# A two-layer routed-expert block with attention between: a reordered prologue, a written-out tail ahead of layer 2, and one wait for four quarter loads

## The chip, the cores and the metric

The kernel runs on one core of a Trainium2 chip. The metric is device time of one execution in microseconds (us). TensorE is called PE, VectorE DVE, ScalarE ACT, GpSimd POOL, and SyncE, which issues most transfers, SP.

## What is computed

```python
x = x + 0.5 * ffn(layernorm(x))        # 4096 tokens of 256, 8 experts, 2 chosen per token
x = x + attn(layernorm(x))
x = x + 0.5 * ffn(layernorm(x))        # the same weights again

def ffn(xf):
    probs = softmax(xf @ Wg);  top_vals, top_idx = top_k(probs, 2)
    loc = running count of each (choice, token) within its expert; keep = loc < 1280
    gates = top_vals * keep, divided by their sum
    hid = inp[e] @ W_in[e];  a, g = split(hid);  out_e = (gelu(a) * g) @ W_out[e]
    return sum over the two choices of gates * out_e[expert, loc]

def attn(x):
    g = gelu(x @ keys.T)                # 1024 keys
    return (g / norm(g) * sqrt(1024)) @ values
```

Everything is float32. Products with full precision are made from two halves, high and low (HI, LO), of each operand, in three products.

## The kernel before

The 4096 tokens are 32 tiles of 128, taken in 8 chunks of 4 tiles (CH = 8, CT = 4). Each engine has one stream of instructions, written by hand, and semaphores order the streams; no planner moves anything. Five stages follow one another.

**Prologue.** For each chunk r: `norm_first` (DVE: statistics of the layernorm), `power_b` (POOL: reciprocal square root), `norm_b` (ACT: normalised rows into one of four slots of `xn`, XN = 4), a store of that slot to DRAM by SP (`store_xn`), transposes by PE (`xn_transposes`, two halves kt), copies by ACT (`xnT_copy`), the router's product by PE (`router_logits`), then on DVE `route_choose` (best two experts, one-hot, running count), on PE `place` (sums across partitions), on DVE `route_place` and `mark` (one-hot rows of the places), on ACT `code_partitions`, on PE `marks` (scatter by a product), on DVE `add_table`. PE also transposes the keys behind chunk 2; POOL splits the attention's values into halves (L500, L501) and the first expert's weights in four quarters (`split`, L363); ACT rounds the high halves (`weights_hi`, L790). `norm_b(r)` for r of 4 and more waits until the store of chunk r - 4 has left its slot.

After the last chunk `route_rows` makes the row lists (`rows_in`, L1003), `gates` the gates. POOL copies ten columns of `rows_in` into `cur_in` and gathers the first four chunks of slots by indirect DMAs (`load_slots`, L385, eight of them).

**Layer 1 and layer 2** (`experts`): four pairs of experts, each expert five chunks of 256 slots, four steps in each chunk. A step is twelve products on PE (L602), gelu on ACT, product and split on DVE (L1069 to L1073), six products on PE (L615). During a chunk ACT and DVE split one quarter of the next expert's weights (`weights_hi`, `split_weights` L1048); in the second half of the last pair there is none to split. SP loads a quarter when the split of the same quarter of the expert before has freed the buffer. POOL gathers slots and earlier sums and stores results; DVE adds a chunk's result when its sums have landed (L1088). The gates go to DRAM (`store_gates`), are fetched by slot (`load_gates`) and also written behind the stored rows (`add_gates`), and the POOL loop waits for that write.

**Attention** runs 64 steps (c, st), eight per chunk: `scores(n)` and `values(n - 3)` on PE, gelu, rounding and squares on ACT, `ring` and statistics on DVE, sums of squares on POOL (L517). The routing of layer 2 for chunk c - 2 is threaded into the steps of chunk c. **Tail**: the loop runs three further rounds of c without scores, in which what is left (values of step 63, sums of squares, attention added to x, routing of the last two chunks, called 14 and 15 below, and four splits of expert 0's weights on POOL) keeps the places it has in the loop.

Of the kernel before, what the change touches and what calls it, by code (L numbers as in the profile page):

```python
# [52 lines left out]
MARK_COLS = K * CT * (P + 3 * ST_ALL)  # L53
EPS = 1e-5
HI, LO = 0, 1
# [4 lines left out]
def macaron_kernel(nc, x_in, key_in, val_in, wg_in, w_in, w_out, out):  # L60
# [15 lines left out]
    with ExitStack() as ctx:  # L76
# [45 lines left out]
        stats = sb("stats", [P, 3, CT, 6])  # L122
        mv = sb("mv", [P, 3, CT, 2])
        var = sb("var", [P, 4, CT])
        rstd = sb("rstd", [P, 4, CT])
        neg_mean = sb("neg_mean", [P, 3, CT])
        shift = sb("shift", [P, 3, CT])
# [70 lines left out]
        keyT_psum, keyT_hi, keyT_ready, val_ready = sem("keyT_psum"), sem("keyT_hi"), sem("keyT_ready"), sem("val_ready")  # L198
# [18 lines left out]
        def lna_bank(c, kt):  # L217

            return bank[4] if c == 0 and kt == 1 else TP

# [8 lines left out]
        def _(sp):  # L229
# [33 lines left out]
            def experts(layer):  # L263
                load_weights(1, PIECES * layer * E)
# [44 lines left out]
        def _(pool):  # L309
# [42 lines left out]
            def power_b(r):  # L352
                power_shift(1 + r % 2, r, varb_ready, rstdb_ready)

            def power_norm(c):
                power(3, c, msq_ready, norm_ready)
# [9 lines left out]
            def experts(layer):  # L366
# [8 lines left out]
                def copy_mask(b, e):  # L375
# [3 lines left out]
                    nc.gpsimd.tensor_copy(cur_mask[:, b, :, :], choice_mask[:, cols, :]).then_inc(cur_ready, 1)  # L379

# [111 lines left out]
            for c in range(CH):  # L492
                if c + 3 < CH:
                    power_b(c + 3)
                if c < 4:
                    if c == 0:
                        pool.wait_ge(val_loaded, 32)
                    st = slice(c * (ST // 4), (c + 1) * (ST // 4))
                    raw = val_raw[c // 2][:, c % 2 * (ST // 4):(c % 2 + 1) * (ST // 4), :]
                    link(nc.gpsimd.tensor_copy(val[:, HI, st, :], raw))  # L500
                    nc.gpsimd.tensor_tensor(val[:, LO, st, :], raw, val[:, HI, st, :].bitcast(F32), ALU.subtract).then_inc(val_ready, 1)  # L501
                else:
                    split(0, 0, c - 4)
            pool.wait_ge(val_ready, 4)
# [5 lines left out]
            for c in range(CH + 3):  # L510
# [21 lines left out]
        def _(pe):  # L532
# [109 lines left out]
            for c in range(CH):  # L642
                if c >= 1:
                    pe.wait_ge(marks_ready, c)
# [598 lines left out]
```

## Time and profile before

| what | us |
|---|---|
| median of 3 runs | 1129.76 (1128.05 to 1131.62) |
| the profiled execution | 1129.71 |
| its span, first to last instruction | 1127.6 |
| PE busy | 1024.2 (91%) |
| DVE busy | 783.8 (70%) |
| POOL busy | 669.8 (59%) |
| ACT busy | 412.3 (37%) |

The span is what the views show; 2.1 us of the profiled execution lie outside it. A time such as 87.13 is a start, in us from the beginning of the span. Busy shares are means over stages; the stages before layer 1 and between the attention and layer 2 are far from them.

### The profile page before, as it was taken

The numbers are of one execution on the slowest core, as the hardware profiler recorded it, in microseconds if no ns is written. First come the engines' busy times: TensorE is split into PE (matmuls) and PEld (weight loads), VectorE is DVE, ScalarE is ACT, GpSimd is POOL, SyncE is SP. The second block draws the span as 40 slices with busy tenths as digits, with TensorE's granted clock in tenths as the row PEclk, the third lists the DMA queues.
The fourth block names the chain that finished last, engine by engine and source line by source line (L and its number), as shares of the span: only waits on it lengthen the run. The fifth ranks groups of instructions, "written<-read, shape, count | busy, mean of one in ns | idle before, by whom it ended". The sixth has DMA issues, their size and how long they took to land. (4 is left out here: it accounts for less than half of the span.)

```text
span 1127.6 us, 22685 instructions
## 1 busy us (share of the span) xinstructions
PE 1024.2 (91%) x7922; PEld 992.5 (88%) x7922; DVE 783.8 (70%) x2350; ACT 412.3 (37%) x826; POOL 669.8 (59%) x698
## 2 busy tenths in 40 slices
PE   3865999999999999679999999459999999999996
PEld 3765999999899999669998889449999999999996
DVE  3996777677677786545566665666777787777764
ACT  3632322222222222166777776322222322222221
POOL 4425677676676776435444444346777776777764
PEclk9956999999999999889999999659999999999998
DMA  9424334333343322150111111134343243432220
GB/s 361 142 78 97 112 113 117 99 106 115 102 113 102 109 70 82 62 193 20 38 39 38 39 38 39 56 96 92 114 123 102 77 126 112 130 92 75 64 66 22
DMA packets 73734, 106.24 MB, mean 94 GB/s; under 512 B 21918, under 2 KB 54690, under 8 KB 73584
## 3 DMA queue, kind: packets, MB, share of 16 engines
q0 software_dynamic: 23680, 56.62, 17.9%
q1 hardware_dynamic: 49968, 48.45, 13.8%
q8 instruction: 57, 0.93, 0.3%
q14 instruction: 29, 0.24, 0.1%
HBM read 81.98 MB, written 37.95 MB: 106 GB/s over the span
## 5 line engine op out<-in xcount | busy, mean ns | idle before, releaser
L602 PE MATMUL bank<-xT,w_hl 128*128 128x256 f32 x3840 | 522.7, 286 | 6.5 <-issue 3.7
L602 PEld LDWEIGHTS bank<-xT,w_hl 128*128 128x128 f32 x3840 | 486.2, 193 | 7.7 <-issue 4.1
L808 ACT ACTIVATE act<-bank 128x256 f32<-128x256 f32 x320 | 122.9, 384 | 534.5 <-PE bank L602 534.5
L615 PE MATMUL bank<-w_hl,m_ring 128*128 128x256 f32 x1920 | 283.4, 283 | 4.6 <-DVE m_ring L1073 2.6
L615 PEld LDWEIGHTS bank<-w_hl,m_ring 128*128 128x128 f32 x1920 | 253.2, 192 | 6.2 <-DVE m_ring L1073 3.6
L1069 DVE TENSOR_TENSOR act<-act,bank 128x256 f32<-128x256 f32 x320 | 133.8, 418 | 148.7 <-ACT act L808 148.1
L385 POOL DMA_INDIRECT slots<-normed_tokens,cur_in x160 | 162.1, 1013 | 72.0 <-issue 32.6
L1073 DVE TENSOR_TENSOR m_ring<-act,m_ring 128x256 fp32r<-128x256 f32 x320 | 137.1, 428 | 10.9
L517 POOL TENSOR_TENSOR sqsum<-sqsum,sq 128x512 f32<-128x512 f32 x56 | 72.5, 1296 | 110.2 <-ACT sq L877 110.0
L410 POOL DMA_INDIRECT token_sums<-slots,cur_out x80 | 86.0, 1075 | 46.7 <-issue 23.7
L1071 DVE CAST m_ring<-act 128x256 fp32r<-128x256 f32 x320 | 103.2, 322 | 11.0
L410 POOL DMA_INDIRECT out_x<-slots,cur_out x80 | 84.7, 1059 | 39.3 <-issue 21.2
L1185 DVE TENSOR_TENSOR w_hl<-act,w_hl 128x512 fp32r<-128x512 f32 x64 | 48.7, 761 | 83.5 <-ACT w_hl L868 83.5
L401 POOL DMA_INDIRECT slots<-out_x,cur_out x80 | 83.6, 1045 | 35.8 <-issue 24.1
L702 PEld LDWEIGHTS bank<-val,w_hl 128*128 128x128 f32 x768 | 100.3, 191 | 5.0
L401 POOL DMA_INDIRECT slots<-token_sums,cur_out x80 | 84.1, 1051 | 33.2 <-issue 25.0
L691 PE MATMUL bank<-w_hl,keyT 128*128 128x512 f32 x384 | 102.6, 404 | 0.7 <-ACT w_hl L852 0.7
L702 PE MATMUL bank<-val,w_hl 128*128 128x256 f32 x768 | 101.9, 283 | 0.0
L1088 DVE SCALAR_TENSOR_TENSOR slots<-bank,slot_gate,slots 128x256 f32<-128x256 f32 x160 | 69.5, 475 | 24.5 <-DMA slots<-out_x,cur_out 9.3
L691 PEld LDWEIGHTS bank<-w_hl,keyT 128*128 128x128 f32 x384 | 69.3, 192 | 13.0 <-ACT w_hl L852 1.1
L340 POOL TENSOR_TENSOR rstd<-var,neg_half 128x4 f32<-128x4 f32 x32 | 33.3, 1041 | 58.3 <-DVE var L915 51.5
L584 PE MATMUL bank<-ident,slots 128*128 128x128 f32 x320 | 49.8, 280 | 14.3 <-DMA slots<-normed_tokens,cur_in 7.6
(135 smaller groups left out, 990.5 us busy)
## 6 DMA issues: line engine op xcount, KB each, us to landing
normed_tokens<-xn SPq DMA_DIRECT2D x16, 516.0 KB, 3.7
w_raw<-in_L_ffn_W_in SPq DMA_DIRECT2D x32, 256.0 KB, 3.1
w_raw<-in_L_ffn_W_in SPq DMA_DIRECT2D x16, 384.0 KB, 3.1
w_raw<-in_L_ffn_W_out SPq DMA_DIRECT2D x16, 384.0 KB, 3.4
x<-in_L_attn_inputs SPq DMA_DIRECT2D x8, 512.0 KB, 7.6
out_x<-x SPq DMA_DIRECT2D x8, 512.0 KB, 2.9
x<-token_sums SPq DMA_DIRECT2D x7, 512.0 KB, 7.3
slots<-normed_tokens,cur_in POOLq DMA_INDIRECT x160, 3.5
```

What stands on the lines that cost most here:

```text
L385: nc.gpsimd.indirect_dma_start(out=slot_in[q % IN_BUFS][:, s, :], out_offset=None, in_=xnorm, in_offset=bass.IndirectOffsetOnAxis(ap=cur_i ...
L401: nc.gpsimd.indirect_dma_start(out=sum_rows[q % 2][:, s, :], out_offset=None, in_=sums[layer], in_offset=bass.IndirectOffsetOnAxis(ap=cur_ ...
L410: nc.gpsimd.indirect_dma_start(out=sums[layer], out_offset=bass.IndirectOffsetOnAxis(ap=cur_out[:, q // CPE, n:n + 1], axis=0), in_=sum_ro ...
L517: nc.gpsimd.tensor_tensor(sqsum[:, c % 2, :], sqsum[:, c % 2, :], sq[:, n % 2, :], ALU.add).then_inc(sq_added, 1)
L602: mm = nc.tensor.matmul(bank[s % 4][:, half * SW:(half + 1) * SW], w_in_hl[:, (q // CPE) % 2, a, kt, f0:f0 + P], xT[:, q % 2, c, kt, 0:SW] ...
L615: mm = nc.tensor.matmul(bank[4 + q % 2][:, sl * D:(sl + 1) * D], m_ring[:, s % 4, a, sl * P:(sl + 1) * P], w_out_hl[:, q // CPE, c, ft, :] ...
L691: mm = nc.tensor.matmul(bank[n % 2][:], keyT[:, a, kt, st * P:(st + 1) * P], aT[:, c % 2, b, kt, :], start=(m == 0 and kt == 0), stop=(m = ...
L702: mm = nc.tensor.matmul(bank[2 + 2 * (c % 2) + t // 2][:, (t % 2) * D:(t % 2 + 1) * D], ring[:, n % RING, a, t * P:(t + 1) * P], val[:, b, ...
L808: nc.scalar.activation(m_act[:, s % 4, :], bank[s % 4][:, 0:SW], ACT.Gelu).then_inc(gelu_done, 1)
L1069: nc.vector.tensor_tensor(h, h, bank[s % 4][:, SW:2 * SW], ALU.mult).then_inc(hid_done, 1)
L1071: nc.vector.tensor_copy(m_ring[:, s % 4, HI, :], h).then_inc(hid_hi, 1)
L1073: nc.vector.tensor_tensor(m_ring[:, s % 4, LO, :], h, m_ring[:, s % 4, HI, :].bitcast(F32), ALU.subtract).then_inc(hid_ready, 1)
```

## The change

- **Prologue.** Statistics buffers for all eight chunks (ATT = 9); six chunks of `norm_first` (EARLY = 6) instead of three ahead of the loop, without the wait for ACT. PE takes chunk 0's router product ahead of chunk 1's transposes, and cuts each later product in two: two tiles ahead of `place(c)`, two behind it. ACT puts `norm_b(r + 1)` ahead of `xnT_copy(r, 0)`. The one-hot is one instruction instead of two.
- **Splits.** The values are split by ACT and DVE in the second half of layer 1's last pair. Of expert 0's weights POOL keeps two quarters in each layer; DVE takes quarters 2 and 3 in `split_first`, between `route_rows` and `gates`.
- **Quarter loads.** SP waits once for all four splits of expert 0 and then issues the loads of expert 1's four quarters.
- **First gathers** read `rows_in` itself; the copy to `cur_in` comes behind them.
- **Tail.** The three extra rounds are written out: values of steps 61 to 63 at once, then sums of squares, both halves of a chunk's transposes together (a second bank), and on ACT and POOL quarters of the weight split between the routing steps.

```diff
@@ PE, prologue
+                if r == 0:
+                    router_logits(0)
-            router_logits(0)
             for c in range(CH):
+                if c + 1 < CH:
+                    pe.wait_ge(logits_read, c + 1)
+                    router_logits(c + 1, range(CT // 2))
                 if c >= 1:
                     pe.wait_ge(marks_ready, c)
                 place(c, bank[5])
...
-                        router_logits(c + 1)
+                        router_logits(c + 1, range(CT // 2, CT))
@@ ACT, prologue
             for r in range(2, CH + 2):
+                if r + 1 < CH:
+                    norm_b(r + 1)
                 if r < CH:
                     xnT_copy(r, 0)
-                if r + 1 < CH:
-                    norm_b(r + 1)
@@ DVE, prologue
-            for c in range(3):
+            for c in range(EARLY):
                 norm_first(c)
...
-                if c + 3 < CH:
-                    norm_first(c + 3)
+                if c + EARLY < CH:
+                    norm_first(c + EARLY)
...
             route_rows(0, RT, bank[4])
+            split_first(0) 
             gates(0)
@@ SP
             def experts(layer):
-                load_weights(1, PIECES * layer * E)
+                sp.wait_ge(w_split, PIECES * (layer * E + 1))
+                load_weights(1)
@@ POOL
+                for q in range(4):
+                    load_first(q)
                 copy_rows(cur_in, rows_in, 0, 0)
-                pool.wait_ge(cur_ready, copies[0])
-                for q in range(4):
-                    load_slots(q)
...
+            split(0, E, 0)
+            power_norm(CH - 1)
+            split(0, E, 1)
+            power_b(2 * CH - 1)
@@ PE, tail
+            for n in range(ATT_STEPS - ALAG, ATT_STEPS):
+                values(n)
+            pe.wait_ge(att_added, CH - 1)
+            sum_squares(CH - 1)
+            xn_transposes(2 * CH - 2, 0, tp_free)
+            xn_transposes(2 * CH - 2, 1, (att_added, CH - 1))
...
+            router_logits(2 * CH - 1)
+            pe.wait_ge(table_added, 2 * CH - 2)
+            marks(2 * CH - 2, bank[0])
+            pe.wait_ge(marks_ready, 2 * CH - 1)
+            place(2 * CH - 1, bank[1])
@@ DVE, tail
+            mean_square(CH - 1)
+            add_table(2 * CH - 3, bank[0])
+            attention_norm(CH - 1)
+            route_choose(2 * CH - 2)
+            route_place(2 * CH - 2, bank[1])
+            add_table(2 * CH - 2, bank[0])
+            route_choose(2 * CH - 1)
+            route_place(2 * CH - 1, bank[1])
+            route_rows(1, bank[3], bank[0])
+            split_first(1)
             gates(1)
```

PE in the prologue, chunk 1 to chunk 2, before (128x8 is the router's product, `slots` marks, `onehot` and `prefix` place, `xn` transposes):

```order
L556 MATMUL bank<-onehot,before 128x64
L557 MATMUL bank<-prefix,ones 128x64
L540 MATMUL bank<-ident,xn 128x128 x4
L548 MATMUL bank<-wg,xnT 128x8 x8
L540 MATMUL bank<-ident,xn 128x128 x4
L568 MATMUL bank<-slots 128x160 x8
```

The same place on PE in the changed kernel:

```order
L566 MATMUL bank<-wg,xnT 128x8 x4
L575 MATMUL bank<-onehot,before 128x64
L576 MATMUL bank<-prefix,ones 128x64
L557 MATMUL bank<-ident,xn 128x128 x4
L566 MATMUL bank<-wg,xnT 128x8 x4
L557 MATMUL bank<-ident,xn 128x128 x4
L587 MATMUL bank<-slots 128x160 x8
```

Half of the next chunk's router product now stands ahead of `place`.

ACT in the prologue, from chunk 3's first transpose copy on, before (`xn<-x` is `norm_b`, here of chunk 4; `bank` to `xnT` or `act` a transpose copy, here of chunk 3; `slots` is `code_partitions`):

```order
L758 COPY act<-bank 128x512
L763 ACTIVATE xn<-x,shift,rstd 128x256 x4
L797 ACTIVATE slots<-slots,pcol 128x640
L758 COPY act<-bank 128x512
L758 COPY xnT<-bank 128x512
```

And in the changed kernel:

```order
L803 ACTIVATE xn<-x,shift,rstd 128x256 x4
L798 COPY act<-bank 128x512
L842 ACTIVATE slots<-slots,pcol 128x640
L798 COPY act<-bank 128x512
L803 ACTIVATE xn<-x,shift,rstd 128x256 x4
```

Chunk 4's normalisation, with its wait for a free slot, now stands ahead of both copies of chunk 3.

PE in the tail, behind the last scores, before (`val` is the attention's second product, `ones_col` the sums of squares, `prefix,ones 128x8` the totals):

```order
L702 MATMUL bank<-val,w_hl 128x256 x36
L540 MATMUL bank<-ident,xn 128x128 x4
L568 MATMUL bank<-slots 128x160 x8
L702 MATMUL bank<-val,w_hl 128x256 x12
L540 MATMUL bank<-ident,xn 128x128 x4
L711 MATMUL bank<-ones_col,sqsum 128x1 x4
L548 MATMUL bank<-wg,xnT 128x8 x8
L556 MATMUL bank<-onehot,before 128x64
L557 MATMUL bank<-prefix,ones 128x64
L540 MATMUL bank<-ident,xn 128x128 x4
L568 MATMUL bank<-slots 128x160 x8
L540 MATMUL bank<-ident,xn 128x128 x4
```

And in the changed kernel:

```order
L727 MATMUL bank<-val,w_hl 128x256 x48
L736 MATMUL bank<-ones_col,sqsum 128x1 x4
L557 MATMUL bank<-ident,xn 128x128 x8
L587 MATMUL bank<-slots 128x160 x8
L566 MATMUL bank<-wg,xnT 128x8 x8
L575 MATMUL bank<-onehot,before 128x64
L576 MATMUL bank<-prefix,ones 128x64
L557 MATMUL bank<-ident,xn 128x128 x8
L566 MATMUL bank<-wg,xnT 128x8 x8
L587 MATMUL bank<-slots 128x160 x8
```

The last values come first, transposes go eight at a time, and chunk 14's marks stand behind chunk 15's router product.

## Rows read from the trace of the kernel before

**Rows 1.** Windows: us, then busy us (count) by engine, granted clock, DMA share, GB/s

```profile
98.00:400.00 302.00, 295.55 (x2448) 294.74 (x2449) 221.32 (x571) 84.86 (x188) 211.46 (x220) 0.99 0.39 111
...
700.00:750.00 50.00, 22.17 (x147) 19.32 (x145) 31.95 (x124) 16.56 (x28) 17.71 (x17) 0.65 0.14 43
```

**Rows 2.** Timeline of DVE in the prologue: start, us, what, [idle before it <- releaser]

```profile
22.59 0.19 DVE L921 COPY logits<-bank 128x32 f32<-128x32 f32 x1 [11.13 <-PE bank L548]
...
24.76 1.38 DVE L908 BATCH_NORM_STATS2 stats<-x 128x6 f32<-128x256 f32 x4
...
26.73 0.22 DVE L978 TENSOR_TENSOR picked<-bank,onehot 128x64 f32<-128x64 f32 x1
...
29.36 0.48 DVE L957 TENSOR_TENSOR slots<-slots,tile_code 128x640 bf16<-128x640 bf16 x1
...
73.77 0.19 DVE L921 COPY logits<-bank 128x32 f32<-128x32 f32 x1 [0.45 <-PE bank L548]
...
80.84 0.18 DVE L921 COPY logits<-bank 128x32 f32<-128x32 f32 x1
...
86.73 0.48 DVE L957 TENSOR_TENSOR slots<-slots,tile_code 128x640 bf16<-128x640 bf16 x1
...
97.99 0.69 DVE L1040 TENSOR_TENSOR xT<-bank,xT 128x512 fp32r<-128x512 f32 x1 [1.99 <-ACT xT L803]
```

**Rows 3.** Chunk 0's store: DMA view of 14 to 16 (us to landing), then SP's timeline

```profile
normed_tokens<-xn SPq DMA_DIRECT2D x1, 516.0 KB, 20.6
...
14.76 1.27 SPq L242 DMA_DIRECT2D normed_tokens<-xn  x1
```

**Rows 4.** Timelines of ACT and of PE around chunk 2 of the prologue

```profile
36.67 2.08 ACT L763 ACTIVATE xn<-x,shift,rstd 128x256 f32<-128x256 f32 x4 [2.51 <-POOL shift L347]
...
39.37 0.57 ACT L758 COPY act<-bank 128x512 f32<-128x512 f32 x1
...
39.61 1.33 PE L568 MATMUL bank<-slots 128*128 128x160 bf16 x8 [1.91 <-ACT slots L797]
...
41.75 3.42 PE L548 MATMUL bank<-wg,act 128*128 128x8 f32 x16
...
45.91 3.59 PE L659 MATMUL bank<-ident,w_raw 128*128 128x128 f32 x16
```

**Rows 5.** Timelines of PE, DVE and POOL in the tail ahead of layer 2

```profile
701.71 4.47 PE L702 MATMUL bank<-val,w_hl 128*128 128x256 f32 x36
...
712.85 1.66 DVE L1167 SCALAR_TENSOR_TENSOR x<-bank,rstd,x 128x256 f32<-128x256 f32 x4 [1.13 <-POOL rstd L340]
...
716.55 0.18 DVE L921 COPY logits<-bank 128x32 f32<-128x32 f32 x1
...
717.96 7.15 POOL L363 TENSOR_TENSOR w_hl<-w_raw,w_hl 128x768 fp32r<-128x768 f32 x4
...
721.64 1.85 DVE L939 TENSOR_TENSOR_SCAN prefix<-carry_mask,onehot 128x80 bf16<-128x80 bf16 x1
...
730.51 3.55 PE L548 MATMUL bank<-wg,xnT 128*128 128x8 f32 x16 [0.77 <-ACT xnT L758]
...
734.10 0.19 DVE L921 COPY logits<-bank 128x32 f32<-128x32 f32 x1 [4.69 <-PE bank L548]
```

**Rows 6.** Timelines of DVE and PE at the start of layer 2

```profile
742.86 0.20 DVE L1003 TENSOR_SCALAR rows_in<-sq 128x80 int32<-128x80 f32 x1
...
749.70 0.69 DVE L1040 TENSOR_TENSOR xT<-bank,xT 128x512 fp32r<-128x512 f32 x1 [0.94 <-ACT xT L803]
...
777.36 0.98 PE L615 MATMUL bank<-w_hl,m_ring 128*128 128x256 f32 x6 [1.32 <-DVE m_ring L1073]
```

**Rows 7.** Timelines of DVE and POOL in layer 1, one weight split beside gathers

```profile
130.88 0.95 DVE L1048 TENSOR_TENSOR w_hl<-w_raw,w_hl 128x768 fp32r<-128x768 f32 x1
...
129.84 1.01 POOL L401 DMA_INDIRECT slots<-token_sums,cur_out  x1 [0.38 <-issue]
131.16 1.55 POOL L401 DMA_INDIRECT slots<-token_sums,cur_out  x1 [0.30 <-issue]
```

More of the change, by code:

```diff
@@ L53 @@
 MARK_COLS = K * CT * (P + 3 * ST_ALL)
+EARLY = 6
 EPS = 1e-5
+ATT = 1 + CH
 HI, LO = 0, 1
@@ L219, in lna_bank, with xnT_bank, sumsq_bank, kind_of @@
             return bank[4] if c == 0 and kt == 1 else TP
+        def xnT_bank(r, kt):
+            return bank[2] if r >= 2 * CH - 2 and kt == 1 else TP
+        def sumsq_bank(c):
+            return bank[3] if c == CH - 1 else RT
+        def kind_of(r):
+            return 1 + (r if r < CH else r % 2)
         def xn_slot(r):
@@ L494, in _ @@
                     power_b(c + 3)
[L495 to L504, printed above, removed]
+                if c >= 4:
+                    if c < 6:
+                        split(0, 0, c - 4)
             experts(0)
@@ L509, in _ @@
             power_a(1)
-            for c in range(CH + 3):
+            for c in range(CH):
                 for st in range(ST):
                     n = c * ST + st
-                    if st >= 1 and n < ATT_STEPS:
+                    if st >= 1:
                         pool.wait_ge(sq_done, n + 1)
@@ L717, in _ @@
             tp_free = (axT_ready, KT)
-            for c in range(CH + 3):
+            for c in range(CH):
                 for st in range(ST):
                     n = c * ST + st
-                    if n < ATT_STEPS:
-                        scores(n)
-                    if 0 <= n - ALAG < ATT_STEPS:
+                    scores(n)
+                    if n >= ALAG:
                         values(n - ALAG)
-                    if st in (1, 2) and 2 <= c < CH + 2:
+                    if st in (1, 2) and c >= 2:
                         xn_transposes(CH + c - 2, st - 1, tp_free)
@@ L811, in front @@
                     b = q // CPE
+                    if ft == 0 and q % CPE and last and b == 1 and layer == 0:
+                        values_hi(q % CPE - 1)
                     if ft == 0 and q % CPE and not (last and b == 1):
@@ L856, in _ @@
                 lna_hi(0, kt)
-            for c in range(CH + 3):
+            act_e.wait_ge(val_ready, 4)
+            for c in range(CH):
                 for st in range(ST):
@@ L1020, in route_rows, with split_first @@
                 link(nc.vector.tensor_tensor(loc[:, 1, :], loc[:, 1, :], gate_t[:, 1, :], ALU.add))
+            def split_first(layer):
+                for m in range(2, PIECES):
+                    cols = slice(m * WP, (m + 1) * WP)
+                    dve.wait_ge(w_hi, layer * E * PIECES + (m + 1))
+                    nc.vector.tensor_tensor(w_hl[:, 0, LO, cols], w_raw[:, cols], w_hl[:, 0, HI, cols].bitcast(F32),
+                                            ALU.subtract).then_inc(w_split, 1)
             def gates(layer):
@@ L1076, in front @@
                         slots_lo(i, q + 1)
+                    if ft == 0 and q % CPE and last and q >= CPE and layer == 0:
+                        values_lo(q % CPE - 1)
                     if ft == 0 and q % CPE and not (last and q >= CPE):
```

162 lines of the change are left out of this document (96 added, 66 removed).

## The prediction

> **What bounds the kernel now.** I read the windows by stage first. In layer 1 PE is busy 295.6 of 302 us at full clock, and from 700 to 750 it is busy 22.2 of 50 us [rows 1]: inside the layers nothing that spares another engine counts, and the time to be had lies in the prologue and in the stretch between the last scores and layer 2, where one chain through DVE, PE, ACT and POOL sets the end. Then I read the timelines of these two stretches. In the prologue the reader should see DVE going from one chunk into the next with hardly an idle stretch: chunk 6's choice starts at 73.77, chunk 7's at 80.84, chunk 7's one-hot rows are done at 86.73 + 0.48 = 87.21, and the first expert product waits for the subtraction at 97.99 [rows 2]. In the tail the reader should see one chunk's choice on DVE stretched from 716.55 to 721.64 + 1.85 = 723.49, while POOL runs four splits from 717.96 on, and the next chunk's choice only at 734.10 [rows 5].
>
> **Prologue.** On DVE a chunk's choice takes 24.76 - 22.59 = 2.2 us, the statistics behind it 26.73 - 24.76 = 2.0, and place and one-hot rows 29.36 + 0.48 - 26.73 = 3.1 [rows 2]. Three of the five statistics blocks leave the loop for the idle 11.13 us ahead of 22.59 [rows 2], so up to 5.9 us of DVE work goes from the path; the values' and two quarters' splits leave POOL. A chunk without statistics went in 80.84 - 73.77 = 7.1, from which I take 0.7 for a POOL split that lay beside it (an estimate, out of 7.15 / 4 = 1.8 for a split [rows 2, 5]): DVE alone could go at 6.4 per chunk.
>
> PE can about keep that: from the marks of one chunk to the place of the next it has marks (1.2 of the 1.33), half a router product (3.42 / 2 = 1.7) and the place with its way to DVE (0.4), 3.3 in all, before DVE's 3.1 [rows 2, 4]. Again 6.4.
>
> But up to chunk 3 something else is late. The order on ACT puts chunk 4's normalisation ahead of chunk 3's copies, and this normalisation waits until chunk 0's store has left its slot: issued at 14.76 and landed 20.6 later, at 35.4 [rows 3]. Nothing in the change makes that transfer shorter, since the same loads stand ahead of it in SP's queue. Before, the same normalisation began at 36.67, with chunk 3's first copy already done [rows 4], so the store cost nothing. Now everything that the earlier start won (chunk 0's choice comes some 4.5 us sooner, an estimate: the router product no longer waits for chunk 1's transposes) is queued behind it on ACT: normalisation 2.0, first copy 0.6, four transposes 1.1, second copy 0.6, then half a router product 1.7 and the place 0.4 on PE. Chunk 2's place is back on DVE at 35.4 + 6.4 + 0.4 for the ways between engines = 42.2, and its one-hot rows end at 45.3. Behind that place PE has two groups of transposes and half a product (0.9 + 1.7 + 0.9), the sixteen key transposes (3.5 of the 3.59), marks 1.2, half a product 1.7 and the place 0.4 [rows 4]: 52.5, one-hot rows of chunk 3 at 55.6. Three chunks at 6.4 and one, without a key correction, at 6.2 give 81.0; two remaining POOL splits can hold DVE for up to 1.8 each, and I take 0.5 each: chunk 7's rows end at 82.0 instead of 87.21. **Gain 5.2.** The bounds: the store not in the way 4 more, the contention at its upper end 2.6 less, nothing from PE's half products 1.5 less, PE at its higher clock in these stretches up to 1.5 more.
>
> **Split on DVE ahead of the gates, and the first gathers.** Two splits of 0.9 (a weight split on DVE shows 0.95 with its overlap [rows 7]) stand between row lists and gates and delay `gates` by 1.8. In layer 1 DVE sat idle for 1.99 between the gates and the subtraction at 97.99 [rows 2], so that is covered, and the gathers start up to 1 us earlier: gain 0.1. In layer 2 the idle was 0.94 [rows 6]: **cost 0.9**. The queues behind it: the gates' store on SP, the loads of expert 1 behind that, and POOL's fetch of the gates, which comes after eight gathers in any case.
>
> **Quarter loads.** SP stands in `store_gates` until the gates are done, and all four splits of expert 0 are done before them on the same DVE stream. One wait or four: 0. For a cost, ACT's first split of expert 1 would have to wait for loads 1.8 later, and it stands only in the second chunk of layer 1. Cost 0, at most 0.5.
>
> **Values.** Four casts and four subtractions fall in the second half of layer 1's last pair, at the places where other chunks have the weight split of 0.95 [rows 7], which PE's 295.6 of 302 covers [rows 1]. If that cover were gone the price would be 4 x 0.7 = 2.8. I take 0.
>
> **Tail.** Values of the last four steps take 4.47 / 3 = 1.5 at most each from 701.71 on: done at 707.6 in one go [rows 5]. Before, the addition to x began at 712.85. Between them sums, eight transposes, marks of 13 (1.33) and the table remain; the bounds are 0 and 5.2 us earlier, and I take 1.9 from these steps: 711.0. From there 716.55 - 712.85 = 3.7 to the choice of chunk 14, at 714.7. That choice took 723.49 - 716.55 = 6.9 beside the four splits, and takes 2.2 without them [rows 2, 5], since one split follows the sums at once and the second ends near 711.5. Place 0.4, then 2.1 until ACT may code the partitions, 0.8 for that, two copies 1.2 (0.6 each [rows 4]): 721.5, against 730.51 [rows 5]. Router product 3.55, marks of 14 now behind it 1.3, table 0.5: the choice of chunk 15 begins at 726.9 instead of 734.10. **Gain 7.2.** The lower bound is 3: the splits' 4.7 with 1.7 given back to the marks that now stand in front of the choice; the upper 9, if PE runs that product at its higher clock.
>
> **Early in layer 2** PE waited 1.32 at 777.36 for a product that DVE owed [rows 6], since DVE sat on sums that POOL fetches only after the gates' last write. POOL's gathers start 0.3 to 0.5 sooner after the row lists and the first product 0.9 later, so that chain is 1.2 nearer: **gain 1.2**, bounds 0 and 1.3.
>
> Here a rule speaks against the change. A fetch on POOL took 1.55 instead of 1.01 beside a weight split on DVE [rows 7]. The Trainium skill (SBUF — State Buffer, section "SBUF: two separate sides") says that such a DVE operation can keep POOL from writing descriptors until it ends, so the two new splits would each hold a gather back. By the row that is 2 x 0.5 on gathers 3 to 8, by the rule up to 2 x 0.95; the first two gathers, on which the first product waits, are issued before. It would use up the 1.2.
>
> **The sum.** 1129.71 profiled (its span 1127.6 and 2.1 outside it; the median of the runs is 1129.76, the same) - 5.2 - 0.1 + 0.9 - 7.2 - 1.2 = **1116.9 us**.
>
> **The rivals.**
> 1. *The store does not hold ACT* (it lands sooner, or the slot is free for another reason): the prologue gains 4 more, 1112.9. For it: PE, DVE and ACT all have the room. Against it: 20.6 us to landing in a queue that the change leaves as it is [rows 3].
> 2. *The prologue gives nothing*: half products and marks on PE set a period like the 7.1 of before, and the stall at chunk 4 takes the rest: 1122.1. For it: 6.4 on both engines leaves no slack at all. Against it: the three statistics blocks are gone.
> 3. *The gathers held back*: POOL's descriptors wait for `split_first`, the wait early in layer 2 stays: 1118.1. It is the rule cited above.
> 4. *The tail does less*: the choice of chunk 15 waits behind marks of 14, gain 3: 1121.1.
> 5. *Slower*: stores. With the fourth to seventh normalisation now the first thing that ACT does in its round, a store that lands late stops copies, marks and place together, one us for one us. Each us beyond 35.4 costs one; from 35.4 + 12.8 = 48.2 on the kernel is slower than before. Earlier stores meet the values' and keys' loads in the same queue, which speaks for a later landing; that 13 us more would be needed speaks against it. At a landing of 55 the time is 1136.5.
> 6. *The joined wait does nothing*: that is in the forecast, at 0.
>
> **How the numbers follow.** Forecast 1116.9, with 1114 to 1120: 0.60. Rival 1: 0.14; 2: 0.11; 3: 0.06 (within the forecast's own range); 4: 0.05; 5: 0.03; 0.01 for what I don't see. The range of 1111 to 1122.5 takes in the first four and leaves out some 0.1 to 0.15. About 0.3%, 3.4 us, is what a measurement of this kernel can tell from no change. All cases but rival 5 and the outer ends of 2 and 4 lie more than that below: faster 0.93, same 0.04, slower 0.03.
>
> **What would show it.** ACT's normalisation of chunk 4 starting at about 35.4, with a transfer as releaser, and chunk 3's copies behind it; chunk 7's one-hot rows done near 82; the first subtraction of layer 1 near 92.8; the choice of chunk 14 in about 2.2 us with no long `onehot` or scan; 12 us between that choice and the next; DVE without a wait for ACT ahead of layer 2's first subtraction; PE without the 1.32 early in layer 2; the layers themselves unchanged. The prediction is wrong if ACT doesn't stop in chunk 3's round, if PE's wait for marks grows beyond DVE's work, or if the layers change their length.

## The result and the profile after

| what | before | after |
|---|---|---|
| median of 7 runs, us | 1130.84 (1128.05 to 1132.24) | 1123.23 (1121.27 to 1125.41) |
| the profiled execution | 1129.71 | 1121.27 |
| its span | 1127.6 | 1119.5 |
| PE, DVE, POOL, ACT busy | 1024.2, 783.8, 669.8, 412.3 | 1024.0, 776.2, 659.2, 413.9 |

The ratio is 0.9936 (95% interval 0.992 to 0.9952): 0.64% faster. The direction was forecast, the size was not: 1116.9 was predicted, with a range up to 1122.5. The two spans differ by 8.1 us; the same work lies between the same marks in both, so they can be cut into four stages.

| stage | before | after | difference |
|---|---|---|---|
| start to the first product of layer 1 | 98.74 | 92.71 | -6.0 |
| to the last step of scores (700.25; 695.51) | 601.5 | 602.8 | +1.3 |
| to the first product of layer 2 (750.45; 738.97) | 50.2 | 43.5 | -6.7 |
| to the end | 377.2 | 380.5 | +3.4 |

The stretches the change was about gave 12.7 us, and layers that it hardly touches gave 4.7 back. First the prologue: ACT and DVE in the changed kernel (columns as in [rows 2], against [rows 2, 4]).

```profile
35.24 2.08 ACT L803 ACTIVATE xn<-x,shift,rstd 128x256 f32<-128x256 f32 x4 [7.71 <-DMA normed_tokens<-xn]
37.22 0.56 ACT L798 COPY act<-bank 128x512 f32<-128x512 f32 x1
...
80.99 0.48 DVE L1012 TENSOR_TENSOR slots<-slots,tile_code 128x640 bf16<-128x640 bf16 x1
...
91.98 0.68 DVE L1103 TENSOR_TENSOR xT<-bank,xT 128x512 fp32r<-128x512 f32 x1
```

ACT stands 7.71 us until chunk 0's store has landed, and chunk 3's copy stands behind the normalisation, as forecast; chunk 7's rows are done at 81.47. The tail, against [rows 5, 6], from DVE's, PE's and POOL's timelines:

```profile
709.91 0.18 DVE L978 COPY logits<-bank 128x32 f32<-128x32 f32 x1
...
711.84 0.33 DVE L994 TENSOR_TENSOR_SCAN prefix<-carry_mask,onehot 128x80 bf16<-128x80 bf16 x1
...
716.52 3.58 PE L566 MATMUL bank<-wg,xnT 128*128 128x8 f32 x16 [1.02 <-ACT xnT L798]
...
721.71 0.18 DVE L978 COPY logits<-bank 128x32 f32<-128x32 f32 x1
...
733.59 0.94 POOL L401 DMA_INDIRECT slots<-normed_tokens,rows_in  x1 [0.30 <-issue]
734.83 1.50 POOL L401 DMA_INDIRECT slots<-normed_tokens,rows_in  x1 [0.30 <-issue]
```

The scan of chunk 14's choice takes 0.33 instead of 1.85, and the choice 2.3 us in all instead of 6.9.

What went the other way stands in layer 2. PE's waits there, and DVE at the first long one:

```profile
763.62 0.98 PE L634 MATMUL bank<-w_hl,m_ring 128*128 128x256 f32 x6 [0.20 <-DVE m_ring L1136]
777.89 0.98 PE L634 MATMUL bank<-w_hl,m_ring 128*128 128x256 f32 x6 [0.43 <-DVE m_ring L1136]
843.95 1.36 PE L634 MATMUL bank<-w_hl,m_ring 128*128 128x256 f32 x6 [1.95 <-DVE m_ring L1136]
938.05 0.98 PE L634 MATMUL bank<-w_hl,m_ring 128*128 128x256 f32 x6 [1.62 <-DVE m_ring L1136]
...
837.72 0.86 DVE L1153 SCALAR_TENSOR_TENSOR slots<-bank,slot_gate,slots 128x256 f32<-128x256 f32 x2
842.69 0.42 DVE L1132 TENSOR_TENSOR act<-act,bank 128x256 f32<-128x256 f32 x1 [4.11 <-ACT act L853]
...
837.72 0.38 ACT L853 ACTIVATE act<-bank 128x256 f32<-128x256 f32 x1 [1.30 <-PE bank L621]
```

DVE stands for 4.11 us at 838.6, and the view names ACT's gelu as what it waited for. But that gelu was done at 837.72 + 0.38 = 838.10, before DVE fell idle: the named releaser is not the cause. The windows show what it cost PE behind the gap (the column after the busy times is the granted clock):

```profile
838.00:844.00 6.00, 4.05 (x35) 3.84 (x33) 1.82 (x6) 1.59 (x4) 4.21 (x6) 1.00 0.43 113
844.00:848.00 4.00, 4.00 (x21) 4.00 (x22) 3.13 (x9) 0.00 (x0) 3.39 (x3) 0.57 0.25 67
```

After 1.95 us without work PE is granted half its clock (1.2 instead of 2.4 GHz) for 3.4 us, which costs 1.7 more. The two gaps make 1.95 + 1.7 + 1.62 = 5.3 us; smaller waits early in layer 2 (0.63 instead of 1.85 in all) and a clock that is back at full 2.9 instead of 5.5 us behind the layer's first product give some 2.5 of it back (1.85 - 0.63, and half of 5.5 - 2.9). What DVE waited for shows in the DMA view, in the queue that carries instructions: first the page of the changed kernel (packets, MB, share of 16 engines' time).

```profile
q8 instruction: 57, 0.93, 0.3%
q14 instruction: 39, 0.32, 0.1%
```

Then its window from 837 to 844.

```profile
q14 instruction: 3, 0.02, 1.8%
```

Before, the page counts 29 packets on q14, now 39, and three of the ten lie in these 7 us. By the trace's DMA records they start at 838.1, 840.9 and 843.4, 8 KB each. DVE's branch back to the head of its loop over the pairs is at 837.1; at the second branch, 931.6, there are three again (932.6, 935.0, 937.5), DVE stands 3.79 us and PE 1.62. That points to DVE's own code, fetched anew, which the next experiments test.

### The profile page after: what moved, and what is told of

Its sections match the earlier page's. It is cut to its first block and busy times, and to the rows that moved or that the text cites. A ratio compares the mean times of both kernels' runs of the same rounds, so it can differ in the third digit from the quotient of the medians.

```text
span 1119.5 us, 22672 instructions
## 1 busy us (share of the span) xinstructions
PE 1024.0 (91%) x7922; PEld 992.7 (89%) x7922; DVE 776.2 (69%) x2342; ACT 413.9 (37%) x830; POOL 659.2 (59%) x686
## 5 line engine op out<-in xcount | busy, mean ns | idle before, releaser
L409 POOL DMA_INDIRECT slots<-normed_tokens,cur_in x144 | 147.0, 1021 | 66.2 <-issue 27.8
L1270 DVE TENSOR_TENSOR w_hl<-act,w_hl 128x512 fp32r<-128x512 f32 x64 | 44.2, 691 | 87.8 <-ACT w_hl L916 87.8
L603 PE MATMUL bank<-ident,slots 128*128 128x128 f32 x320 | 50.0, 280 | 12.7 <-DMA slots<-normed_tokens,rows_in 6.4
L803 ACT ACTIVATE xn<-x,shift,rstd 128x256 f32<-128x256 f32 x94 | 48.7, 590 | 34.6 <-POOL shift L363 26.9
```

Of the source, the lines that this page charges most:

```text
L409: nc.gpsimd.indirect_dma_start(out=slot_in[q % IN_BUFS][:, s, :], out_offset=None, in_=xnorm, in_offset=bass.IndirectOffsetOnAxis(ap=cur_i ...
```

## Experiments: where the loops' code lies

An engine's code comes by DMA in blocks. What the traces let one ask is whether the blocks of a loop are still held when the engine branches back to its head (kept, below) or come again (fetched anew). In the trace's order (waits and register operations counted) the loop of a layer has 277 DVE instructions, and DVE fetches 8 KB about every 128; PE's loop has 1598, and PE fetches 16 KB on q8 about every 256. The change takes some 13 instructions from DVE ahead of layer 2, so that the loop begins there at 1468 instead of 1481. My theory: it now begins a few instructions ahead of the end of a block, touches four blocks instead of three, and four are not kept. The rival: DVE is late because of what it waits for. Both are told apart by idle instructions, waits for a count reached long ago, two in one instruction, that move the code and nothing else. Every group of runs had its own runs of the kernel before (medians 1128.63, 1129.54, 1135.2, 1130.36 and 1128.45 in the five groups), so ratios are compared across groups, times only within one.

**Only DVE's loop moved, in the changed kernel.**

```diff
+                    if 1 <= c < CH and st % 2 == 0:
+                        for _ in range(2):
+                            dve.wait_ge(result_added, 2)
```

> The changed kernel with 28 more DVE instructions that only wait for something long done, spread over the attention, so that DVE's loop of layer 2 lies 28 instructions further on in DVE's code. Theory (code): in the changed kernel this loop begins a few instructions ahead of the end of an 8 KB block of code (128 instructions), so that it touches four blocks instead of three, and at both jumps back three blocks are fetched anew while DVE stands for 4.11 and 3.79 us; PE lost 1.95 us and 1.62 us to it and 1.7 us to the lower clock that followed the first. With the loop shifted these stalls go: profiled time 1116 (1121.27 - 5.3), median about 1118, no instruction packets on q14 right behind the jumps. Rival (data): DVE is late there because the change moved what it waits for (sums, splits, gates); then a shift by idle instructions changes nothing: 1123, the two stalls stay.

Measured 1115.91 against 1128.63, ratio 0.9895 (0.9874 to 0.9916), where the changed kernel as it is has 0.9936: some 4.6 us gained by 28 instructions that do nothing. q14 counts 30 packets, none behind a branch back, and both gaps are gone. The theory holds. (The profiled execution, 1120.01, was the slowest of the six: PE's waits in layer 1 were 2.01 and 1.40 at the first branch, and the clock was at half for 6.8 us behind them.)

**The same fault put into the kernel before.** First `range(4)` in every step of chunks 1 to 7, 112 instructions; then four more.

```diff
+                    if 1 <= c < CH:
+                        for _ in range(12 if n == ST else 4):
+                            dve.wait_ge(result_added, 2)
```

> The kernel before with 112 such instructions on DVE in the attention, which puts its loop of layer 2 at the same place in a block as in the changed kernel. Theory (code): the kernel before now gets the two stalls, with q14 packets behind both jumps back, though nothing else of the change is in it: 3.5 to 5.5 us longer than before, 1134 to 1136. Rival (data): no difference, 1130.8.

> The kernel before with 116 idle DVE instructions in the attention instead of 112: DVE's loop of layer 2 then begins at exactly the place in its 8 KB block where the changed kernel has it. With 112 the blocks were fetched anew behind both jumps (q14 at 847.2, 850.5, 853.0 us), but DVE stood only 1.70 and 1.68 us apiece, since some instructions of the loop still ran out of the first block between two fetches, and PE lost next to nothing. Theory (code, and the cost hangs on the place to the instruction): with the start some four instructions nearer to the block's end the first two fetches follow one another, DVE stands some 4 us at each jump and PE 1.6 to 3.7: 3 to 5 us longer than before. Rival: the stalls of the changed kernel need something else of the change, and this kernel is again within 2 us of before.

With 112 the three packets came behind both branches, as the theory has it, but the time stayed (1129.54 against 1128.63, ratio 1.0014, 0.9993 to 1.0034): my expected 3.5 to 5.5 us missed, since DVE ran on between the fetches and PE never waited behind a branch. With 116, the place of the changed kernel to within an instruction or two, it was 1134.27 against 1129.54, ratio 1.0039 (1.0016 to 1.0061), 4.7 us slower. DVE's and PE's rows of that run:

```profile
854.45 0.42 DVE L1069 TENSOR_TENSOR act<-act,bank 128x256 f32<-128x256 f32 x1 [4.67 <-ACT act L808]
...
855.85 1.01 PE L615 MATMUL bank<-w_hl,m_ring 128*128 128x256 f32 x6 [2.64 <-DVE m_ring L1073]
950.16 0.98 PE L615 MATMUL bank<-w_hl,m_ring 128*128 128x256 f32 x6 [1.80 <-DVE m_ring L1073]
```

So nothing else of the change is needed for these gaps.

**PE's loop.** In layer 1 both kernels show four waits of PE whose releaser is "issue" (5.7 us before, 6.6 after), each behind a branch back, with four q8 packets in some 10 us. Layer 2 shows none. PE's rows in the kernel before:

```profile
197.64 1.67 PE L602 MATMUL bank<-xT,w_hl 128*128 128x256 f32 x12 [1.92 <-issue]
200.87 0.51 PE L615 MATMUL bank<-w_hl,m_ring 128*128 128x256 f32 x3 [1.20 <-issue]
291.71 1.66 PE L602 MATMUL bank<-xT,w_hl 128*128 128x256 f32 x12 [1.80 <-issue]
294.52 0.52 PE L615 MATMUL bank<-w_hl,m_ring 128*128 128x256 f32 x3 [0.79 <-issue]
```

```diff
-            pe.wait_ge(pool_const, 1)
+            for _ in range(241):
+                pe.wait_ge(pool_const, 1)
```

> The changed kernel with 120 more PE instructions that only wait for something done, ahead of its first transposes. Theory (code): PE's loop of layer 1 touches eight blocks of 16 KB in both kernels and fetches them anew at each jump back (four stalls, 6.6 us in the changed kernel, 5.7 before); shifted by 120 it touches seven, as the loop of layer 2 does: 6.6 us less, 1116.6, no q8 packets in layer 1 after its first round. Layer 2's stalls of DVE stay. Rival: these stalls, which the profile puts down to nothing, are not PE's code: no difference.

> The changed kernel with both shifts. Theory (code): the two gains add, 5.3 + 6.6 = 11.9: profiled time 1109.4, median about 1111, faster than either kernel. Rival: 1123.

1123.57 and 1124.40 (before 1128.63): nothing gained. In layer 1 the packets and the waits were gone; in layer 2 they had appeared. At the first branch there, with PE's shift alone:

```profile
833.30 0.59 PE L621 MATMUL bank<-xT,w_hl 128*128 128x256 f32 x3 [1.98 <-issue]
836.51 2.08 PE L621 MATMUL bank<-xT,w_hl 128*128 128x256 f32 x9 [2.62 <-issue]
```

The cause is right, the place was wrong: a shift moves both loops. A shift of 76 fits both:

```diff
+            for _ in range(151):
+                pe.wait_ge(zeros_ready, 1)
             pe.wait_ge(pool_const, 1)
```

> The changed kernel with DVE's loop of layer 2 shifted by 28 instructions as in the first experiment, and PE's code by 76 instead of 120, with waits that are long done and stand in PE's first idle 10 us. In the experiment with 120, PE's loop of layer 1 was fetched once only, but that of layer 2 then reached into an eighth block and stood 1.5 to 3.1 us in four places; and the 120 waits took 107 ns each and held PE's first transposes back by 6 us. Theory (code): at 76 both loops touch seven blocks, no q8 packets between the first round and the last pair of either layer, no such stalls: 1115.9 (DVE's shift alone) - 6.6 = 1109.3. Rival: the stalls move to yet another place, 1114 to 1116.

> The kernel before with PE's code shifted by 76 in the same way. Theory (code): its four stalls in layer 1 (1.92, 1.20, 1.80, 0.79) go: 5.7 us less than before, ratio 0.995. Rival: no difference.

The changed kernel with both shifts took 1111.35 against 1129.54, ratio 0.9844 (0.9814 to 0.9874), without a packet behind a branch. The kernel before with PE's shift alone had eight runs from 1122.8 to 1126.0, as expected, and four from 1132.8 to 1134.9; ratio 0.9986 (0.9958 to 1.0015), inconclusive; the kernel before as it is ran from 1125.1 to 1134.5 in this group. Such groups may come from a loop that ends close ahead of a block's end, so that the block behind it is fetched in some executions only, which is not shown: in one profiled run of that kind (below, ACT's order with PE's shift of 76) PE's blocks were fetched anew at the first branch of layer 2 and not at the second.

**All loops well inside** (such kernels are called placed below). 85 idle instructions on PE in its first 10 us and 100 where it waits ahead of the attention (169 and 200 waits); on DVE 42 in the first two runs, then 20 (changed) and 15 (before).

```diff
+            for _ in range(200):
+                pe.wait_ge(zeros_ready, 1)
             lna_transposes(0, 0, (xT_ready, LAYER_CHUNKS))
@@ DVE
+            for _ in range(40):
+                dve.wait_ge(zeros_ready, 1)
             dve.sem_inc(result_added, 2)
```

> The changed kernel with its loops placed well inside their blocks of code: 42 idle instructions on DVE and 84 on PE in the idle first microseconds, 100 more on PE where it waits 12.9 us ahead of the attention. In the run with a shift of 76 PE's loop of layer 2 ended some 18 instructions ahead of a block's end, and its runs fell into groups (1108.4 twice, 1110.3, 1112.4 to 1114.8), as if the block behind were fetched in some executions and the loop's first one lost. Theory (code): all loops now keep 30 instructions and more from both ends, the runs lie close together at 1106.5 to 1109.5, no packets on q8 or q14 behind a jump. Rival: the scatter has another cause, 1108 to 1115 as before.

> The kernel before with the same idle instructions in the same places, all loops well inside their blocks too. Theory (code): 1121 to 1124 (the group of 1122.8 to 1126 of the run with PE's shift), in a narrow range. Against the changed kernel placed in the same way it shows what the change does apart from where its code lies: by the terms of the prediction 12.8 us, by the two traces 12.8 at the two starts and 0.8 more early in the layers. Rival: the prediction's terms were too high, and the distance is 8 us as between the kernels as they are.

> The changed kernel with PE placed as in the last runs and 20 instead of 42 idle instructions on DVE: with 42 DVE's loop of layer 1 was fetched anew at both jumps (q14 at 196.1 to 203.7 and 287.4 to 294.5 us), by the places seen so far a loop that begins 45 to 61 instructions behind a multiple of 128 in the trace's count is fetched anew and one that begins at 4, 17, 73, 88, 101 or 114 isn't; now they begin at 23 and 79. Theory (code): no packets behind any jump, and 1.4 us less than with 42 (the gaps of 0.79 and 0.63 in layer 1 go). Rival: the gaps in layer 1 stay.

> The kernel before with PE placed as in the last runs and 15 idle instructions on DVE, so that its loops begin at 31 and 87. No packets behind any jump; 6 to 8 us less than the kernel before as it is. Theory: the changed kernel placed in the same way is 12.8 us (the sum of the prediction) to 14 us (the sum of the two starts in the traces, 12.8, and 1.2 early in layer 2) faster than this one. Rival (terms too high): 8 us.

With 42, DVE's loop of layer 1 was fetched anew (q14 40 packets); with 20 and 15 the pages of both kernels have 40 packets on q8 and 29 on q14, none behind a branch. Times: 1114.88 and 1128.86, 14.0 us apart (ratios 0.9814 and 0.9946); then 1113.59 and 1129.53, 15.9 us apart (0.9831 and 0.9972). So with the code out of the way the change is worth about twice what it showed as built, and by both medians more than my 12.8, to which the intervals reach down. Two expectations missed: the runs did not draw together (1111.2 to 1116.6), and the kernel before gained 0.3 to 0.5% where 5.7 us of stalls had gone. In its second profile PE waits 2.31 us early in layer 1 and 3.15 early in layer 2, where the kernel before as it is shows none and 1.32, and the clock is at half for 3.4 and 6.8 us behind them:

```profile
777.60 1.65 PE L615 MATMUL bank<-w_hl,m_ring 128*128 128x256 f32 x6 [3.15 <-DVE m_ring L1077]
```

The next section goes after that wait. Where the code is fetched anew, by the begin of a loop, modulo a block, over all runs:

| loop | begins at, fetched anew | begins at, kept |
|---|---|---|
| DVE (277), modulo 128 | 46, 55, 57, 59, 60, 61 | 4, 5, 16, 17, 24, 30, 72, 73, 76, 79, 86, 88, 89, 101, 113 |
| PE (1598), modulo 256 | 126, 133, 152; 112 once | 24, 32, 100, 110, 202, 209, 211, 217, 218, 253 |

Missing records make these uncertain by one or two. The count doesn't start at the edge of a block. If a loop is fetched anew when it touches four blocks (DVE) or eight (PE), the table puts an edge at some 62 to 66 for DVE and near 172 for PE (an estimate from the places in the table): the changed kernel's loop of layer 2, at 60, begins just ahead of one. With 126 the first branch shows the fetch in one profile and not in two.

## Experiments: the terms of the sum

**The gates' write.** What still differed between the profiles was PE's wait some 34 us behind the row lists. In the placed changed kernel POOL and PE show it in layer 1:

```profile
107.54 0.95 POOL L417 DMA_INDIRECT slots<-token_gates,rows_gate  x1 [0.31 <-issue]
112.22 0.19 POOL L389 COPY cur_in<-rows_in 128x10 int32 x1 [3.73 <-DMA normed_tokens<-half_gate]
...
122.00 1.65 PE L634 MATMUL bank<-w_hl,m_ring 128*128 128x256 f32 x6 [3.44 <-DVE m_ring L1140]
```

```diff
-                sp.dma_start(gates_v, half_gate[:]).then_inc(gates_added, 16)
+                sp.dma_start(gates_v[:, 0:4, :], half_gate[:, 0:4, :]).then_inc(gates_added, 16)
```

> The changed kernel placed as e13, with the write of the gates behind the stored rows cut to the first 4 of 32 columns of tokens, so that the gates of seven eighths of the tokens are left out there. Theory (write): POOL goes on right behind its last fetch of the gates, some 22 us after the row lists instead of 24.0 to 26.3; PE's waits of 3.44 and 0.79 us early in the two layers go, with the lower clock behind the first: 4 to 6 us less than e13, 1107.5 to 1109.5, and the runs lie closer together. Rival: another chain, the gathers or the fetch of the gates, ends as late: no difference.

> The kernel before placed as e14, with the same cut of the write (the gates of seven eighths of the tokens are left out there). Theory (write): the waits of 2.31 and 3.15 us go, each with about 1.7 us of lower clock: 6 to 9 us less than e14, 1121 to 1123. Against the run with the changed kernel this leaves the terms for the prologue, the gathers, the splits and the tail: 5.2 + 0.1 - 0.9 + 7.2 = 11.6 by the forecast, 12.0 to 12.8 by the first products in the traces. Rival: the distance stays at 15.9, so that the forecast's terms were too low.

1108.08 (1106.8 to 1109.9) and 1121.83 (1119.9 to 1123.1), ratios 0.9815 (0.9791 to 0.9839) and 0.9940 (0.9917 to 0.9963) to the kernel before. Against 0.9831 and 0.9972 with the whole write that is some 2 and 4 us less, not the 4 to 6 and 6 to 9 expected, and the intervals overlap in both cases, so the times of these two groups don't settle the size. What the traces do show: in both profiles PE has no wait left early in either layer, and in the changed kernel POOL goes on without one:

```profile
745.93 0.95 POOL L417 DMA_INDIRECT slots<-token_gates,rows_gate  x1 [0.30 <-issue]
746.88 0.20 POOL L389 COPY cur_in<-rows_in 128x10 int32 x1
```

The distance between the two is 13.75 us, where the forecast without its term for the start of layer 2 says 11.6; the intervals of the two ratios don't tell these apart. Over all profiled runs the whole write is issued 15.6 to 17.5 us behind the row lists and POOL goes on 22.8 to 26.4 us behind them; why it lands later in the placed kernels of either sort (8.1 to 10.0 us from the issue until POOL goes on, against 6.7 to 8.5 elsewhere) stays open.

**The splits ahead of the gates**, cut to two columns in layer 2:

```diff
-                    cols = slice(m * WP, (m + 1) * WP)
+                    cols = slice(m * WP, (m + 1) * WP if layer == 0 else m * WP + 2)
```

> The placed changed kernel in which DVE's two splits ahead of layer 2's gates are cut from 768 columns to 2, so that the low halves of two quarters of expert 0's weights are left out there. It measures the term for these splits. Theory: the first subtraction of layer 2 no longer starts right behind the gates but when ACT's copy is done, 0.7 to 0.9 us earlier, and the fourth gather takes 1.0 instead of 1.5 us: time 0.7 to 0.9 us less. Rival (the splits keep POOL from its descriptors and hold the gates' write back, as a rule of the prediction had it): 1.5 to 2.5 us less, with fewer waits of PE in the first 40 us of layer 2.

1116.23 against 1114.88 with them (ratios 0.9834, 0.9810 to 0.9859, and 0.9814, 0.9788 to 0.9839): no gain. PE's rows show why:

```profile
735.98 2.93 PE L621 MATMUL bank<-xT,w_hl 128*128 128x256 f32 x12 [1.40 <-DVE xT L1107]
764.15 1.24 PE L634 MATMUL bank<-w_hl,m_ring 128*128 128x256 f32 x6 [2.89 <-DVE m_ring L1140]
```

The first product came 7.0 instead of 8.3 us behind the row lists, and 28 us later PE waited 2.89 instead of 0.51. The write and the sums behind it hang on the row lists and not on the first product; here POOL even went on 25.5 us behind the lists instead of 23.9, which is part of the longer wait and not of the splits. Work between row lists and first product is covered as far as that wait goes. The gathers all took 0.95 to 1.05 here.

**ACT's old order in the prologue**, three times, with PE's shift of 76 and twice placed:

```diff
-                if r + 1 < CH:
-                    norm_b(r + 1)
                 if r < CH:
                     xnT_copy(r, 0)
+                if r + 1 < CH:
+                    norm_b(r + 1)
```

> As the run with both shifts (76), but in the prologue ACT has its old order again, the first copy of a chunk ahead of the next chunk's normalisation. The prediction says that with the new order the store of chunk 0, landing at 35.2, holds chunk 3's copies behind chunk 4's normalisation, and priced that at up to 4 us. Theory (store): chunk 3's first copy no longer waits, the first product of layer 1 comes 1 to 4 us earlier: 1105 to 1108. Rival (PE and DVE keep the pace anyway, or the normalisation comes later in every round): no difference to the run with both shifts, or 1 to 2 us longer, since each later chunk's normalisation stands behind a copy that waits for PE.

> The placed changed kernel with ACT's old order in the prologue (first copy of a chunk ahead of the next normalisation). With PE's shift of 76 this brought the first product of layer 1 from 92.66 to 91.48, while the time was hidden by code fetched in some executions. Theory (store): 1.2 us faster than the placed changed kernel, not the 4 us that the prediction put on it, since chunk 4's normalisation still begins only when the store has landed and what hangs on it is late all the same. Rival: the store doesn't matter, no difference.

> The changed kernel placed as e13, with ACT's old order in the prologue. Theory (store): the first product of layer 1 comes 1.2 to 1.8 us earlier, as in the two runs with this order so far, not 4; the time falls by less, 0.5 to 1.5, since PE's early wait for sums in layer 1 hangs on the row lists and not on the first product. Rival: no difference.

The first product of layer 1 came at 91.48 instead of 92.66, 92.54 instead of 94.38, 92.86 instead of 93.95: 1.1 to 1.8 us earlier. In the two placed pairs chunk 4's normalisation itself began 0.7 and 0.3 sooner, as the store had landed (36.73 against 37.44, 36.27 against 36.59), so of these the order gave 1.1 and 0.8. The medians were 1113.44 against 1111.35 (with the fetch told above), 1112.70 against 1114.88, 1112.70 against 1113.59. The order costs some 1 us at the first product, not 4, and the times don't settle whether that reaches the end. The store still holds something, the marks, here in the second of these runs:

```profile
39.66 1.33 PE L587 MATMUL bank<-slots 128*128 128x160 bf16 x8 [5.24 <-ACT slots L846]
```

**The old tail** in the placed changed kernel: the further rounds of the loop on PE, ACT, DVE and POOL, all four weight splits on POOL, none on DVE.

```diff
+            for c in range(CH + 3):
...
+                    if st == 1 and c == CH + 1:
+                        for m in range(PIECES):
+                            split(0, E, m)
-            split(0, E, 0)
-            power_norm(CH - 1)
-            split(0, E, 1)
-            power_b(2 * CH - 1)
...
-            split_first(1)
```

> The changed kernel placed as e13, with the tail of the kernel before (the three further rounds of the loop on all engines, four weight splits on POOL, none on DVE ahead of layer 2's gates). By the prediction's terms (7.2 for the tail, 0.9 back for the splits, 1.2 early in layer 2) it is 7.5 us slower than e13, and 5.3 faster than e14. Rival (part of the tail's gain is absorbed early in layer 2): 5 to 6 us slower than e13.

1122.60 against 1113.59: 9.0 us slower, 6.9 faster than the kernel before placed (1129.53). The scan beside POOL's splits is long again (1.80 instead of 0.33). By the traces the stretch from the attention's first transposes to the first product of layer 2 is 5.6 us longer (265.5 against 259.9) and layer 2 3.0 (379.9 against 376.9), with a wait of 3.51 us early in it instead of 0.79 early and 1.17 at 833.53.

## Why the prediction missed

The step that failed is the one I put last, "the layers themselves unchanged", and the sum had no term for it: I costed the instructions that the change adds and removes by what they do, not by where they push the loops behind them. 5.3 us went there in the profiled execution (by the runs with and without the shift, 4.6), more than the 4.4 from 1116.9 to the profiled 1121.3 and most of the 6.3 to the median; 0.9 more went to PE's own fetches in layer 1 (6.6 instead of 5.7). Rivals 2 and 4 name times close to the measured one, 1122.1 and 1121.1, but by mechanisms that the rows rule out: prologue and tail both gave what the forecast said.

Point by point, with times of the tail taken 4.74 us earlier, by which the attention ended sooner:

| step | predicted | profiled |
|---|---|---|
| ACT's normalisation of chunk 4 | 35.4, behind the store | 35.24, behind the store |
| chunk 3's one-hot rows done | 55.6 | 53.71 |
| chunk 7's one-hot rows done | 82.0 | 81.47 |
| first subtraction of layer 1 | 92.8 | 91.98 |
| choice of chunk 14 | 714.7 - 4.74 = 709.96 | 709.91 |
| router product of chunk 15 | 721.5 - 4.74 = 716.76 | 716.52 |
| choice of chunk 15 | 726.9 - 4.74 = 722.16 | 721.71 |

- **Prologue**: 6.0 instead of 5.2 + 0.1. From chunk 2's rows to chunk 3's, with the key transposes between, I allowed 10.3 where 8.8 went (44.92 to 53.71): PE was granted its full clock (0.99) from 48.9 to 52.5, and the half product there took 0.97 instead of 1.7. POOL's two splits I took too low: the choices of chunks 4 and 5 took 3.7 to 3.8 beside them instead of 2.2, 1.5 to 1.6 each where I had 0.5.
- **Rival 1's price** was mis-sized: keeping the store out of the copies' way is worth some 1 us at the first product, not 4. That a later landing costs one for one held: in the kernel placed with 42 PE's wait for chunk 3's copy ended 1.9 later than with the shift of 76 (40.04 against 38.15), the first product 1.7 later (94.38 against 92.66).
- **Splits, +0.9, and early in layer 2, -1.2**: seen in the profile (first subtraction right behind the gates; waits of 0.63 instead of 1.85). But they are one term, not two: what is saved ahead of the first product comes back at that wait. Its size hangs on a write that lands differently from kernel to kernel, and my bounds of 0 and 1.3 were too narrow for that: with both kernels placed that wait is 0.79 instead of 3.15.
- **The rule against the change** (the Trainium skill, SBUF — State Buffer, section "SBUF: two separate sides"): one gather took 1.50 instead of 0.95, not two, so it cost about half of what the row gave and under a third of the rule's upper end; without the splits it is gone.
- **Tail**: the gain of 7.2 less 0.9 is 6.3, the profile shows 6.7.
- **Values and quarter loads**, both 0: PE has no wait in layer 1's last pair, and SP issues the six loads as before, in one go behind the gates. Neither was tried alone.

What the forecast was about thus held: without disturbance by code or write the distance is 13.75 where its terms say 11.6. The range failed because both its ends were made of these terms only.

Placed, the changed kernel is faster than both kernels as they are: 0.9814 and 0.9831 of the kernel before, and 0.9804 (0.978 to 0.9827) with ACT's old order, against 0.9936 as built.

## What to carry to other kernels

A change that adds or removes instructions ahead of a loop moves the loop's code; count where it begins and ends in its blocks, look at the page's instruction queues in both kernels, and compare two versions only when neither fetches its loop anew. An idle gap behind a branch whose named releaser was done long before was such a fetch here. And where two chains start at the same point, a gain on one of them is worth only what the other leaves.

## What I had not expected of the hardware

- By the table DVE's loop of 277 instructions was kept over three blocks of 8 KB and not over four, PE's of 1598 over seven blocks of 16 KB and not over eight. DVE's fetches start 2.4 to 2.8 us apart in the changed kernel. DVE stood 4.11 and 3.79 us behind the branches there, and 1.7 to 4.7 in the kernel before with idle instructions; PE stood twice 0.8 to 3.1 behind a branch, once 3.43 in one go. The Trainium skill (Runtime: NRT & Kernel Launch, section "Instruction fetch mechanics") says that a taken branch to code outside the window that is held waits for a fetch; the traces agree, while it speaks of 16 KiB blocks, as q8 shows them, and a window of two pages, where q14 shows 8 KB and three blocks (DVE) and seven (PE) were kept, so the measurement decides.
- The cost hangs on single instructions: with the head of the loop four instructions further from its block's end the same three fetches cost PE nothing.
- A wait for a count reached long ago is not free on PE: 120 of them took 12.8 us, 107 ns each, and held the first transposes back from 10.8 to 16.7. At the first product of layer 1 nothing of that is left: it came at 93.69, against 93.73 with DVE's shift and no such waits on PE. The 1 us to 92.71 in the changed kernel as it is goes with the store, behind which chunk 4's normalisation began at 36.38 and 36.16 in these two runs and at 35.24 there.
- Most waits of PE of 2 to 3.5 us in the layers cost more than themselves: the granted clock falls to half behind them (0.57 over 844 to 848 behind 1.95 us; 0.51 over 777.6 to 784 behind 3.15 in the placed kernel before). Behind some it stayed up: 1.92 at 197.64 in the kernel before, 2.04 at 289.51 with DVE's shift.
